# Selector products placed between the picks, a filler matmul, an earlier pair of ScalarE copies and finer signals

**Profiler page.** The page is one execution under the profiler, slowest core; times in us unless marked ns, Lnnn a source line. Parts: engine busy times, 40 slices in busy tenths (PEclk is TensorE's granted clock), DMA queues, the critical chain, the costliest instruction groups (busy, mean ns, idle before and its releaser), DMA issues. The chain is left out here.

```text
span 198.4 us, 3443 instructions
## 1 busy us (share of the span) xinstructions
PE 169.6 (85%) x1150; PEld 115.1 (58%) x1150; DVE 106.6 (54%) x362; ACT 68.2 (34%) x189; POOL 63.2 (32%) x107
## 2 busy tenths in 40 slices
PE   7999999989989999999898557178899999999820
PEld 3989896877657565676555324033366666655410
DVE  6779344493743656459976588774233333332200
ACT  2130133036465563344645501130333333333300
POOL 6787772141332222124233050650002211111130
PEclk9999999999999999999999996559999999999985
DMA  5971000599999999993010010111213998000000
GB/s 189 266 177 16 5 7 3 152 268 249 252 261 212 238 411 409 409 407 131 0 44 0 0 40 3 42 43 41 63 41 67 367 353 313 12 23 20 21 30 0
DMA packets 18094, 27.69 MB, mean 140 GB/s; under 512 B 2251, under 2 KB 14141, under 8 KB 18074
## 3 DMA queue, kind: packets, MB, share of 16 engines
q1 hardware_dynamic: 16258, 24.68, 41.8%
q0 software_dynamic: 1632, 2.07, 4.0%
q10 hardware_dynamic: 184, 0.69, 1.0%
HBM read 18.51 MB, written 9.11 MB: 139 GB/s over the span
## 5 line engine op out<-in xcount | busy, mean ns | idle before, releaser
L1355 DVE TENSOR_REDUCE nmax<-psum 128x2 f32<-128x512 f32 x32 | 20.4, 685 | 10.2 <-PE psum L629 10.2
L612 POOL DMA_INDIRECT out<-area,y_row x10 | 9.9, 991 | 49.5 <-DVE area L1525 49.5
L629 PE MATMUL psum<-wup_sb,area 64*128 64x512 f32 (+1 forms) x64 | 24.3, 629 | 0.6 <-ACT area L1028 0.6
L1112 ACT ACTIVATE area<-psum 128x512 f32<-128x512 f32 x32 | 17.2, 598 | 20.0 <-PE psum L629 20.0
L505 POOL DMA_INDIRECT area<-pix,idx_sb x22 | 21.5, 976 | 7.3 <-issue 6.0
L629 PE MATMUL psum<-heads 32*128 32x256 f32 x256 | 18.5, 399 | 3.5 <-DVE nmax L1355 2.1
L629 PE MATMUL psum<-heads,wqk_sb 96*128 96x257 f32 (+1 forms) x80 | 19.5, 371 | 0.6 <-ACT heads L1028 0.5
L1028 ACT ACTIVATE area<-psum 128x256 f32<-128x256 f32 (+5 forms) x26 | 12.8, 494 | 17.8 <-PE psum L940 10.5
L1516 DVE TENSOR_TENSOR area<-area,psum 128x512 f32<-128x512 f32 x10 | 6.9, 687 | 21.7 <-ACT area L1177 16.1
L629 PE MATMUL psum<-w_sb,wup_sb 128*128 128x192 f32 x80 | 17.8, 376 | 0.0
L629 PEld LDWEIGHTS psum<-heads 32*128 32x128 f32 x256 | 12.1, 183 | 7.9 <-issue 6.7
(11 more groups left out here) (182 smaller groups left out, 282.8 us busy)
## 6 DMA issues: line engine op xcount, KB each, us to landing
routed_rows<-empty SPq DMA_DIRECT2D x8, 882.0 KB, 13.5
wup_sb<-wup SPq DMA_DIRECT2D x8, 768.0 KB, 14.8
w_sb<-w SPq DMA_DIRECT2D x8, 384.0 KB, 16.7
heads<-wup SPq DMA_DIRECT2D x4, 768.0 KB, 5.4
heads<-w SPq DMA_DIRECT2D x4, 384.0 KB, 6.4
area<-routed_rows SPq DMA_DIRECT2D x8, 98.0 KB, 2.0
k<-consts ACTq DMA_DIRECT2D x1, 660.5 KB, 4.0
wqk_sb<-wqk SPq DMA_DIRECT2D x1, 384.0 KB, 6.6
```

Of the source, the lines that this page charges most:

```text
L612: pool.indirect_dma_start(out=out, out_offset=bass.IndirectOffsetOnAxis(ap=y_row[:, i:i + 1], axis=0), in_=y[:, i, :], in_offset=None, bou ...
L629: return pe.matmul(dst, lhs, rhs, start=first, stop=last)
L1112: act.activation(pt[:, h, :, 0:N], T_BANK[head][:, :].rearrange("p (j n) -> p j n", j=HALVES), ACT.Exp).then_inc(pt_ready, 1)
L1355: dve.tensor_reduce(nmax[:, head // HG % 2, :, head % HG], S_BANK[head][:, :].rearrange("p (i n) -> p i n", i=HALVES), AX_X, ALU.max, nega ...
```

**Timings so far.**

- time, median of 3 (lowest to highest): 201.44 us (200.56 to 203.33)
- profiled execution: time, span: 200.28 us, 198.4 us
- PE busy: 169.6 us, 85%
- DVE busy: 106.6 us, 54%
- ACT busy: 68.2 us, 34%
- POOL busy: 63.2 us, 32%

**Task.**

```python
def _level(x, idx, W, b, p, gp):
    t = x.reshape(Bsz, C, h, p, h, p).transpose(0, 2, 4, 3, 5, 1).reshape(Bsz, h * h, p * p * C)
    t = t[:, idx]                                  # a gather of pixels by index
    t = t.reshape(Bsz, h * h // gp, gp * p * p * C)
    return t @ W.T + b
...
y = jnp.concatenate(outs, axis=-1)
h = y @ Wf.T + bf                                  # [4, 256, 192]
h = jnp.concatenate([broadcast(cls_tok), h], axis=1)
h = h + attention(_layernorm(h))                   # 8 heads of 24, 257 tokens
h = h + routed_ffn(_layernorm(h))                  # softmax router, one of 8 experts per token
```

**Modification.** Only spreads 0 and 1 run ahead of the picks, followed by one filler product of zeros over 384 columns into bank 0. Spreads 2, 3 and 4 run behind picks 1, 2 and 3. ScalarE does the first two `xt` copies ahead of the first two `h1` copies. TensorE signals each token tile, and VectorE waits for two signals per image.

```diff
             pe.wait_ge(run_ready, 2)
-            for q in range(SELECTED // BATCH):
-                spread_runs(q)
+            spread_runs(0)
+            spread_runs(1)
+            mm(bank[0][:, 0:384], zeros[:, 0:P], zeros[:, 0:384], True, True)
             pe.wait_ge(table_in, 16)
             pick_runs(0)
             pick_runs(1)
+            spread_runs(2)
...
             pick_runs(2)
+            spread_runs(3)
...
             pick_runs(3)
+            spread_runs(4)
...
                     dst = bank[b][:, half * C:(half + 1) * C]
                     mm(dst, tok_l[:, b, half, :], tok_r[:, :], True, False)
                     at = K_I1 + ((b % 2) * HALVES + half) * P
-                    last = mm(dst, k[:, at:at + P], f1[:, b // 2, :], False, True)
-                last.then_inc(tok_mm, 1)
+                    mm(dst, k[:, at:at + P], f1[:, b // 2, :], False, True).then_inc(tok_mm, 1)
...
             for t in range(CLS):
+                if t == 0:
+                    tasks(FIRST[0:2])
                 if t == 2:
-                    tasks(FIRST[0:4])
+                    tasks(FIRST[2:4])
...
             def token_moments(b):
-                dve.wait_ge(tok_mm, b + 1)
+                dve.wait_ge(tok_mm, HALVES * (b + 1))
```

**Forecast.** The first 35 us, where TensorE and VectorE picks lead to the tokens, hold up everything behind. Plus 0.3 plus 0.2 minus 1.0, about minus 0.5 us, likeliest 200.8 us; range 199.4 to 202.3 us.

**After the run.** Run time went up by 0.99%.

The kernel after takes 202.88 us (median of 20 runs, 202.41 to 205.95) against 201.22 us before (20 runs). The ratio is 1.0099, 95% interval 1.0079 to 1.0119: the change costs about 2.0 us. The ratio compares the fast runs (19 of each kernel, means 203.08 and 201.09 us), so it is not quite that of the two medians. I had forecast 200.8 us.

What follows compares the result with a forecast made beforehand.

Steps and rivals of the forecast that it cites:

- The moved products: Behind picks 1 to 3, twelve products cost perhaps 0.7 us of TensorE; VectorE limits that stretch, so 0.2 us counts.
- The earlier rise of the clock: At the first picks, the full-height filler brings TensorE's clock up sooner, saving 0.6 to 1.4 us.
- The filler's delay of the first pick: Ahead of the picks, 384 columns take about 1.5 us at the low clock, so picks begin about 0.3 us later.
- what the picks lose or gain passes on at face value: Behind the picks, gathered-pixel copies and final transposes wait for the last pick, so the picks' gain passes on in full.
- ScalarE's order: At ScalarE's copies, reordering gains nothing: the two row copies ended 0.35 us before the turned tokens arrived from TensorE.
- the finer signals: At the token tiles, finer signals change nothing, since VectorE still waits for both.

Runs made afterwards that it cites:

- selector part of the change alone: Kernel before with only spreads 2 to 4 moved behind picks 1 to 3 and the filler of 384 columns: 202.57 us against 200.19 us, ratio 1.0115.
- two other parts of the change alone: Kernel before with only ScalarE's first two copies of turned tokens ahead of the first two kept rows and a signal per token tile: ratio 0.9994.

**Why the prediction was wrong.**

I forecast 0.5 us less, and the change costs 2.0 us (ratio 1.0099, interval 1.0079 to 1.0119). The forecast of 200.8 us was also 0.1 us off its own sum, as 201.44 less 0.5 us is 200.9 us.

**The main cause.** The twelve selector products were moved from a place where TensorE had to wait anyway, since the first picks can't start before VectorE has made their selectors (5.68 us, against a start at 5.74 us with all products ahead), to three places where TensorE had no idle time and everything waits for it. In two traces with equal first picks (4.27 us long in the kernel before with fillers added only behind the picks, 4.24 us in the kernel after without its filler) the fifth pick started 1.23 us later with the moved products than without. The selector part of the change alone gave a ratio of 1.0115, the kernel after without its filler 1.0102, and the two other parts of the change alone 0.9994.

**The moved products were mis-sized, and this step failed.** I put them down at 0.7 us of TensorE, of which 0.2 us would count, because VectorE seemed to limit the stretch behind the first picks. It did not: from 13.4 to 20.0 us TensorE was busy for 6.60 of 6.60 us in the kernel before, VectorE for 6.50, and the groups were put where TensorE had no gap. Two engines that are both full hide each other in the shares; the one to believe is the one ahead of which the other waits, and from 20 us on VectorE idled 7.4 us for TensorE's picks. The right price is 1.2 to 1.3 us: 0.32 us from the start of each group to the next work, and the rest in the picks ahead of the second and third group and the products behind them, which also take longer (1.13 us against 1.03 us for the class values).

**The earlier rise of the clock is not shown, though the traces fit it.** I expected the first picks to gain 0.6 to 1.4 us. In five traces with the old order of products and no change ahead of the picks, the first two picks took 5.49, 5.17, 5.17, 5.46 and 4.27 us, mean 5.11; in five traces with the moved products and the filler 4.50, 4.47, 4.88, 5.06 and 3.63 us, mean 4.51. That is 0.60 us less, the low end of the forecast, but each group spreads over more than 1.2 us, and without the filler one trace had 4.24 us; so neither the gain nor the filler as its reason is clear of chance. The filler's delay of the first pick was 0.15 us, not 0.3. In the same ten traces the fifth pick starts at 17.23 us on average with the old order and at 18.16 us with the new one, 0.93 us later; in the profiled execution of the kernel before it starts at 17.67 us, latest of the five, which hides more than half of the loss.

**That what the picks lose or gain passes on at face value was wrong as well.** Up to 79 us it does to 0.1 us, but then TensorE's clock decides. A delay of 1.71 us ahead of the tokens cost the kernel before about 2.65 us (ratio 1.0132, interval 1.0093 to 1.0172) and the kernel after about 0.1 us (1.0106 with it, 1.0099 without). In nine of the eleven profiled executions the clock falls to 1.2 GHz in late attention (between 97 and 119 us); in the kernel after 16 matmuls of a head group took 1.94 us instead of 1.07 us there. In those of the kernel before and of the kernel after with the delay it falls only in the routing stage behind it. The fall in late attention is not the change's alone: it also stands in a trace of the kernel before with only ScalarE's order and the signals changed (granted clock 0.67 from 111.7 to 115.1 us). What differs is how much low clock there is: by the mean granted clock of the runs, an estimated 22.0 us in the kernel after (0.945, 19 runs) against 18.3 us in the kernel before (0.954, 56 runs); with the delay of 1.71 us it is 18.1 us in the kernel after and 21.0 us in the kernel before.

Of the 2.0 us of the change about 0.9 us is the mean lateness of the fifth pick. The remaining 1 us fits the 3.7 us more at the low level: among runs of one kernel each us of it goes with 0.2 to 0.3 us of time, which makes an estimated 0.7 to 1.1 us. This split rests on a correlation and was not isolated by an experiment: a delay of 0.85 us in the kernel before gave 1.0068 with an interval (1.0037 to 1.0100) that also holds the mere delay. Why the clock falls where it does stays open.

The Trainium skill, in "TensorE: Matmul & The Clock Gate", section "What's actually happening", says that the gate's observation of the array does not start anew with a kernel, so that the transition point varies from run to run. The traces agree that it varies: with the order of instructions unchanged ahead of them, the first two picks took between 4.27 and 5.49 us. The same section of the Trainium skill puts the variation at 500 ns to either side; here the length of the picks alone spans 1.22 us, so in this kernel it is larger.

**Right:** ScalarE's order and the finer signals have no effect that shows (ratio 0.9994 with these two parts alone, interval 0.9961 to 1.0027). The copies of turned tokens waited for TensorE, with 5.67 us of idle time ahead of them, and VectorE still waits for both tiles of an image.

**What to carry to other kernels.**

Work that sits in front of a stage in which its engine must wait anyway is free; before it is spread over the stage to start that stage sooner, look whether the first task can start sooner at all, and whether the engine has any idle time where the work goes. Small products cost their full start to start time there (0.32 us for four that are recorded as 0.39 us long), and more in their neighbours (three groups cost 1.3 us, not 0.96 us). Where TensorE's clock can fall, one pair of traces doesn't size a change: compare several traces of a kernel whose start is unchanged, compare the mean granted clock over all runs, and put a plain delay of known size into both kernels to see what lateness is worth.

**What the runs showed of the hardware.**

The granted clock in the profile's rows reads 1.00 from the start of the span, yet the first picks took 0.34 us for each matmul against 0.20 us later. In one trace a fall that the granted clock does show lay upon the fifth pick, and there the same kind of matmul took 0.34 us too (eight in 2.68 us). So TensorE was at its lower level for most of the first picks: the level ahead of the first rise has to be read from the durations.

A delay of 1.71 us ahead of 150 us of unchanged work cost between about 0.1 and 2.65 us, depending on the kernel that it was put into. And two kernels, the kernel before with this delay and the kernel after, whose tokens start at the same time (36.27 and 36.24 us) and whose matmuls run alike to about 0.1 us until 97 us, had the clock fall at 97 us in the one and at 112 us in the other.
